# DLRM tower: ScalarE copies both column tiles of a product bank in one instruction

## The edit

ScalarE copies a whole bank of products at once, over partitions 0 to 117 (`SPAN`), the ten unused partitions between the halves among them. So that these hold something, it first writes both banks from `ident`, and TensorE's first products wait for that. ScalarE also copies every group of turned features. VectorE copies neither, and the two semaphores of each kind become one.

```diff
+    SPAN = P // 2 + TWO
...
-        def gram_copy(copy, t, kb, half):
-
-            mine, at = slice(half * HALF, half * HALF + TWO), kb * GB
-            return copy(cells[mine, t % 2, :, at:at + GB],
-                        ps_gram[(GBANKS * t + kb) % 2][mine, 0:GB * TWO].rearrange("p (i c) -> p c i", i=GB))
...
             def store_cells(t):
-                sp.wait_ge(gram_out_a, GBANKS * (t + 1))
-                sp.wait_ge(gram_out_v, GBANKS * (t + 1))
+                sp.wait_ge(gram_out, GBANKS * (t + 1))
...
                 if n >= 2:
-                    wait_turned(*turn_list[n - 2])
+                    pe.wait_ge(turn_out, n - 1)
...
                 n = GBANKS * t + kb
+                if n == 0:
+                    pe.wait_ge(gram_clear, 2)
                 if n >= 2:
-                    pe.wait_ge(gram_out_a, n - 1)
-                    pe.wait_ge(gram_out_v, n - 1)
+                    pe.wait_ge(gram_out, n - 1)
...
                 act.wait_ge(gram_ready, GBANKS * t + kb + 1)
-                gram_copy(copy, t, kb, 0).then_inc(gram_out_a, 1)
+                copy(cells[0:SPAN, t % 2, :, kb * GB:(kb + 1) * GB],
+                     ps_gram[(GBANKS * t + kb) % 2][0:SPAN, 0:GB * TWO].rearrange("p (i c) -> p c i", i=GB)).then_inc(gram_out, 1)
+
+            def clear_gram(n):
+
+                for at in range(0, GB * TWO, P):
+                    end = min(at + P, GB * TWO)
+                    last = copy(ps_gram[n][:, at:end], ident[:, 0:end - at])
+                last.then_inc(gram_clear, 1)
...
+            act.wait_ge(const_ready, CONSTS)
+            for n in range(2):
+                clear_gram(n)
             take_ids(0, 0)
...
-                if kind == "turn" and not turned_by_dve(*what):
+                if kind == "turn":
                     take_turned(*what)
...
-                elif kind == "turn" and turned_by_dve(*what):
-                    take_turned(*what)
-                elif kind == "gram":
-                    take_gram(*what)
```

More of the change, by code:

```diff
@@ L297, in build @@
         turn_out = sem("turn_out")
-        turn_out_v = sem("turn_out_v")
         hot_ready = sem("hot_ready")
@@ L301, in build @@
         look_out = sem("look_out")
+        gram_clear = sem("gram_clear")
         gram_ready = sem("gram_ready")
-        gram_out_a = sem("gram_out_a")
-        gram_out_v = sem("gram_out_v")
+        gram_out = sem("gram_out")
         stored = [sem(f"stored{n}") for n in range(2)]
@@ L339, in turned_from @@
             return of.rearrange("d (r n) b -> d b r n", n=run)
[L341 to L346, removed]
         def looked_up_to(c, u, tiles):
@@ L484, in _ @@
         def _(pe):
[L485 to L491, removed]
             def turn_group(t, q):
@@ L537, in gram_bank @@
                 if kb == 0:
-                    pe.wait_ge(turn_out, turns_to(t + 1) - turns_by_dve(t + 1))
-                    if t > 1:
-                        pe.wait_ge(turn_out_v, turns_by_dve(t + 1))
+                    pe.wait_ge(turn_out, turns_to(t + 1))
                     pe.wait_ge(look_out, units_to(t // TILES + 1))
                 n = GBANKS * t + kb
+                if n == 0:
+                    pe.wait_ge(gram_clear, 2)
                 if n >= 2:
-                    pe.wait_ge(gram_out_a, n - 1)
-                    pe.wait_ge(gram_out_v, n - 1)
+                    pe.wait_ge(gram_out, n - 1)
                 for i in range(GB):
@@ L564, in mlp_product @@
                         else:
-                            pe.wait_ge(turn_out, turns_to(NT) - turns_by_dve(NT))
+                            pe.wait_ge(turn_out, turns_to(NT))
                     elif n <= MLP_GROUPS * (CHUNKS - 2):
@@ L758, in make_hot @@
                                         accum_out=found[0:VP, n % OH_BUFS:n % OH_BUFS + 1]).then_inc(hot_ready, 1)
[L760 to L764, removed]
             def split_w1(n, k):
@@ L794, in split_slice @@
                                         x_hi[0:KR, k, :].bitcast(F32), ALU.subtract).then_inc(x_ready, 1)
-            def take_turned(t, q):
-                dve.wait_ge(turn_ready, turns_to(t, q + 1))
-                nc.vector.tensor_copy(turned_to(t, q), turned_from(t, q)).then_inc(turn_out_v, 1)
             dve.wait_ge(const_ready, CONSTS)
```

## What the kernel has to compute

```python
e = jnp.stack([tbl_0[ids[:, 0]], ..., tbl_25[ids[:, 25]]], axis=1)
combined = jnp.concatenate([dense_output[:, None, :], e], axis=1)
interactions = jnp.einsum('bfd,bgd->bfg', combined, combined)
iu, ju = jnp.triu_indices(27, k=1)
z = jnp.concatenate([dense_output, interactions[:, iu, ju]], axis=1)
h = jnp.concatenate([z, dense_output], axis=1)
h = jnp.maximum(h @ W_top1 + b_top1, 0.0)     # 607 x 512
h = jnp.maximum(h @ W_top2 + b_top2, 0.0)     # 512 x 256
y = h @ W_top3                                # 256 x 1
```

## Baseline

| | before |
|---|---|
| median of three runs | 400.39 us |
| profiled execution, its own time | 401.14 us |
| its span | 399.3 us |
| TensorE busy | 358.2 us (90%) |
| VectorE busy | 282.0 us (71%) |
| ScalarE busy | 176.8 us (44%) |
| GpSimd busy | 268.7 us (67%) |
| chain that ended last | PE 69%, POOL 18%, issue 6%, ACT 5%, DVE 0% |

### Its profile

The page is one execution under the profiler, slowest core; times in us unless marked ns, Lnnn a source line. Parts: engine busy times, 40 slices in busy tenths (PEclk is TensorE's granted clock), DMA queues, the critical chain, the costliest instruction groups (busy, mean ns, idle before and its releaser), DMA issues.

```text
span 399.3 us, 10297 instructions
## 1 busy us (share of the span) xinstructions
PE 358.2 (90%) x4130; PEld 324.9 (81%) x4130; DVE 282.0 (71%) x775; ACT 176.8 (44%) x321; POOL 268.7 (67%) x284
## 2 busy tenths in 40 slices
PE   1598796988999899989999899989999899987877
PEld 0587685888989899889989799789998799886865
DVE  3699799989857896489847897489847896563010
ACT  3553354444434543455325543455424553356223
POOL 6777777777777777777777777777777777730000
PEclk9998998999999999999999999999999999999889
DMA  7991354153113521144112431134112431132300
GB/s 197 260 210 49 94 179 104 54 124 109 48 53 93 115 81 53 54 116 119 54 54 91 99 97 51 53 105 126 54 53 90 102 97 54 54 84 65 69 7 0
DMA packets 43447, 35.66 MB, mean 89 GB/s; under 512 B 32820, under 2 KB 35524, under 8 KB 43400
## 3 DMA queue, kind: packets, MB, share of 16 engines
q1 hardware_dynamic: 34408, 16.76, 17.2%
q0 software_dynamic: 8832, 18.11, 15.9%
q10 hardware_dynamic: 160, 0.14, 0.1%
HBM read 29.00 MB, written 5.98 MB: 88 GB/s over the span
## 4 chain that ended last, share of the span: by engine, by line
PE 69%; POOL 18%; issue 6%; ACT 5%; DMA 1%; DVE 0%; ACTq 0%; POOLq 0%
PE ps_hot L530 28%; POOL rows L479 18%; PE ps_gram L550 12%; PE ps_mlp L579 10%; PE ps_mlp L585 6%; PE ps_turn L502 6%; ACT x L610 2%; PE ps_mlp L589 2%; PE ps_ids L515 2%; PE ps_ids L579 1%; ACT hidden L694 1%; PE ps_ids L585 1%; PE ps_turn L579 1%; ACT hidden L696 1%; DMA rows<-in_tbl,idx 1%
## 5 line engine op out<-in xcount | busy, mean ns | idle before, releaser
L479 POOL DMA_INDIRECT rows<-in_tbl,idx x276 | 267.8, 970 | 84.9 <-issue 82.0
L756 DVE TENSOR_SCALAR_CACHE_REDUCE onehot<-ids_b,row_no 125x512 fp32r<-125x512 f32 (+1 forms) x326 | 208.4, 690 | 46.0 <-PE ps_hot L530 41.6
L530 PE MATMUL ps_hot<-onehot,tab_hi 125*128 125x256 f32 x588 | 173.1, 321 | 18.4 <-DVE onehot L756 18.4
L530 PE MATMUL ps_hot<-onehot,tab_lo 125*128 125x256 f32 x588 | 154.0, 287 | 0.0
L530 PEld LDWEIGHTS ps_hot<-onehot,tab_hi 125*128 125x128 f32 x588 | 114.6, 195 | 32.2 <-DVE onehot L756 11.3
L530 PEld LDWEIGHTS ps_hot<-onehot,tab_lo 125*128 125x128 f32 x588 | 115.6, 197 | 0.3
L550 PE MATMUL ps_gram<-x 128*54 128x54 f32 x2048 | 60.6, 215 | 10.7 <-ACT x L610 9.7
L550 PEld LDWEIGHTS ps_gram<-x 128*54 128x54 f32 x2048 | 55.2, 130 | 17.2 <-ACT x L610 10.4
L366 DVE COPY cells<-ps_gram 54x432 f32<-54x432 f32 x64 | 39.1, 610 | 35.1 <-PE ps_gram L550 32.5
L610 ACT ACTIVATE x<-ps_turn 128x512 f32<-128x512 f32 (+1 forms) x68 | 45.5, 674 | 36.4 <-PE ps_turn L502 36.2
L610 ACT ACTIVATE cells<-ps_gram 54x432 f32<-54x432 f32 x64 | 33.6, 525 | 47.2 <-PE ps_gram L550 44.5
(11 more groups left out here) (62 smaller groups left out, 224.5 us busy)
## 6 DMA issues: line engine op xcount, KB each, us to landing
gram_scratch<-cells SPq DMA_DIRECT2D x64, 91.1 KB
rows<-in_tbl,idx POOLq DMA_INDIRECT x276, 3.5
pairs<-gram_scratch SPq DMA_DIRECT2D x96, 26.0 KB
x<-in_tbl SPq DMA_DIRECT2D x3, 448.0 KB
rows<-in_r_dense_output SPq DMA_DIRECT2D x16, 64.0 KB
w<-in_tbl SPq DMA_DIRECT2D x2, 448.0 KB
hidden<-in_W_top SPq DMA_DIRECT2D x3, 234.0 KB
cells<-in_tbl SPq DMA_DIRECT2D x1, 560.0 KB
```

What stands on the lines that cost most here:

```text
L479: pool.indirect_dma_start(rows[:, t % 2, row_slot[f], :], None, tables[f - 1], bass.IndirectOffsetOnAxis(ap=idx[:, t, f - 1:f], axis=0)).t ...
L530: last = nc.tensor.matmul(ps_hot[unit % 2][:, j, :], tab[0:VP, s, :], onehot[0:VP, n % OH_BUFS, j, :], start=(s == 0 and part == 0 and j = ...
L756: nc.vector.tensor_scalar(onehot[0:VP, n % OH_BUFS, 0:many, :], ids_b[0:VP, unit % IDS_BUFS, 0:many, :], row_no[UNIT_STEPS[u]][0:VP, s:s + ...
```

## On the chip

Change in run time: -1.4%.

| | before | after |
|---|---|---|
| median | 400.26 us (4 runs, 399.64 to 401.27) | 394.66 us (4 runs, 393.71 to 396.97) |
| profiled execution, its own time | 401.14 us | 393.96 us |
| its span | 399.3 us | 392.1 us |
| VectorE busy | 282.0 us | 236.5 us |
| ScalarE busy | 176.8 us | 186.8 us |

The change makes the kernel faster: the ratio is 0.9862, 95% interval 0.9825 to 0.9898, or 5.6 us of the median.

The account below looks back on a forecast made before the run. TensorE bounds the kernel from about 97 us, GpSimd's gathers before. Bank release (0.7 us less) and last store (0.1 less), against the later lookup copy (0.7 more), gave 0.1 to 0.2 us less: 400.2 us, range 398.9 to 401.4.

Parts of the forecast that it names:

- The step that failed: Between 97 and 346 us, TensorE has no wait on VectorE left, so VectorE's 48 us of copies lie off the path.
- The bank's earlier release: Where TensorE waits for a product bank, five times in the long stretch, some three in the tail: 85 ns less, about 0.7 us.
- The fourth turn copy ahead of the lookup copy: On ScalarE before even tiles' first products: lookup copy starts 0.1 us later, seven times, 0.7 us; if wholly ahead, 4.8 us more.
- ScalarE's copy over 118 partitions: ScalarE's product copy stays near 525 ns, since its 432 elements per partition stay and only partitions grow from 54.
- The first 97 us: The chain runs along GpSimd's gathers, so VectorE time saved there only lengthens TensorE's wait for their data.

## Looking back

### Why the prediction was wrong

The prediction was no change, 400.2 us with a range of 398.9 to 401.4. Measured were 394.66 us against 400.26, a ratio of 0.9862 (0.9825 to 0.9898).

**The main cause.** VectorE's copies of the even tiles' products cost it its lead over TensorE (the time by which one-hot columns are ready before TensorE takes them), and TensorE then took its lookup steps at VectorE's pace. A step on two tables holds VectorE for 0.667 us and TensorE for about 0.475. With four one-hot buffers the program lets VectorE work at most three steps ahead. In an even tile four copies of 0.64 us each (from the start of one to VectorE's next instruction) used up that lead: right behind the fourth, TensorE took columns 0.06 us after they were ready, where it is 1.29 us after the change. The next nine steps lie between transposes, where TensorE too needs about 0.71 us a step, so VectorE hardly regained it. Then came seven steps in a row, and from the third on TensorE got its columns one step at a time: 28 matmuls took 4.23 us before and 3.55 after, and nearly the same in all five such chunks. That is 0.68 of the 1.08 us that a chunk gained.

Divided by tile, the copies show that this is the cause. When VectorE kept the copies of the odd tiles alone, those 28 took 3.55 us and the kernel 395.69 us; when it kept those of the even tiles alone, they took 4.21 us and the kernel 399.69, the kernel before being at 400.20 on that chip. When VectorE only waited at the old places, without copying, the kernel took 395.00 us against 401.22 for the kernel before on another chip, so it was the work and not the waiting.

**The step that failed.** The prediction said that no wait of TensorE on VectorE was left in the long stretch, so that VectorE's 48 us lay off the path and were worth nothing. VectorE's product copies of the even tiles were worth 0.88 us a chunk (45.25 to 44.37; the turn copies, moved in that run too, made 0.05 of it when moved alone). The list of waits has indeed no such row, not even when asked for these seven steps alone, because a step's wait was too short to show: a matmul is recorded as 0.28 us long while the next can start after 0.12, so a pause of less than the difference lies under the record of the matmul before. What the profile did show was the pace: 28 matmuls in 4.23 us, 0.151 each, beside 8 of the same matmuls in 0.95 us, 0.119 each, elsewhere in the same chunk. The busy share of TensorE, 43.89 of 45.25 us, counted the paced steps as work; after the change it was 42.82 us of 44.17 for the same matmuls.

The Trainium skill, "Perfetto Trace Analysis", section "Identifying the Most-Contended Engine", says that matmul busy time is not a good measure of how close TensorE is to its roofline, because matmuls are pipelined, and names the FLOPs reached and the busy share of the weight loads instead. The trace agrees: in the seven steps matmul busy is 100% in both kernels, weight loads 3.62 of 4.23 us (86%) before and 3.42 of 3.55 (96%) after.

**The bank's earlier release: right mechanism, too small.** The prediction gave 85 ns for each of eight waits, about 0.7 us in all. With the odd tiles' banks alone copied whole, a chunk took 45.01 us instead of 45.25, and the 128 products of the odd tile 3.44 us instead of 3.62 (166.14 to 169.76 before): 0.18 to 0.24 us a chunk. Over the six odd tiles in which the trace before has this wait, that makes 1.1 to 1.4 us, an estimate; the time itself does not show it clear of noise (399.69 us, ratio 0.9986, 0.9955 to 1.0017). The size was wrong because the waits did not become 85 ns shorter but went: before, the weight loads of an odd tile's third bank waited 0.17 us (at 167.99) and the second 64 products took 1.81 us where the first took 1.74; after, no such wait is listed.

**The fourth turn copy ahead of the lookup copy: no cost.** The prediction charged 0.1 us in each of seven tiles. From the start of the fourth transposes to the first products it was 2.47 us before and 2.45 after, since the lookup copy starts 0.56 us after the added copy, where the prediction counted 0.65. The turn copies were without effect altogether: moving them alone to ScalarE gave 400.69 us, ratio 0.9979 (0.9951 to 1.0007).

**ScalarE's copy over 118 partitions: as predicted.** It took 531 ns, the half copy 525.

**The first 97 us: as predicted in kind.** They stay paced by the gathers. In the profiled executions of the two kernels GpSimd's 72nd gather began at 96.29 and at 95.27 us, but with the products half of the change alone, which took 394.86 us, at 96.33. Of the 7.2 us between the two spans about 1 us is therefore most likely scatter and no effect of the change.

### What to carry to other kernels

When one engine feeds another step by step, compare the pace of both in every stretch: the time from one step's start to the next, against the same instructions where they run freely. A stretch in which the consumer is busy without a pause and advances at the producer's pace is bound by the producer, though no wait is listed. Work taken from the producer is worth most where a long row of steps at the consumer's own speed follows before the lead can be rebuilt: here 32 copies were worth 0.88 us a chunk and the other 32, of the same length, 0.24, most of it from the earlier release of the bank.

### What the runs showed of the hardware that was not expected

An instruction of VectorE with two inputs in SBUF held up gathers of GpSimd. In the run where VectorE subtracted a broadcast SBUF tile from itself 64 times, into a buffer that nobody reads, 19 gathers between 97 and 346 us began 0.12 to 0.21 us behind such an instruction, and they took 1.22 to 1.31 us instead of 0.94 to 0.95. The timeline of that run, start us, us, instruction:

```profile
315.77 0.95 POOL L467 DMA_INDIRECT rows<-in_tbl,idx  x1 [0.30 <-issue]
...
316.83 0.60 DVE L786 TENSOR_TENSOR idle<-ident 54x432 bf16<-54x432 f32 x1 [0.46 <-PE ps_gram L529]
317.02 1.23 POOL L467 DMA_INDIRECT rows<-in_tbl,idx  x1 [0.30 <-issue]
...
320.04 0.60 DVE L786 TENSOR_TENSOR idle<-ident 54x432 bf16<-54x432 f32 x1
320.16 1.30 POOL L467 DMA_INDIRECT rows<-in_tbl,idx  x1 [0.30 <-issue]
```

Both longer gathers end 0.82 us after the instruction ends (318.25 after 317.43, 321.46 after 320.64), though they began at different points of it. A gather that had begun before the instruction kept its 0.94 us (at 314.52, the instruction at 314.97).

The kernel before has the effect too, once a chunk, where VectorE subtracts for the layers' input: its instruction of 0.95 us began at 147.80 us, and the gather that began at 148.33 took 1.24 us and also ended 0.82 us after it.

VectorE's copies from PSUM did no such thing: in the kernel before, a gather that began 0.14 us behind one (132.07 behind 131.93) took 0.95 us. Nor did the one-hot steps, which read SBUF too (a gather at 144.58, 0.12 us behind one, took 0.94).

The slower gathers are the likely reason why that run came to 406.81 us, but that was not tried. TensorE waited 3.4 us for gathered data before 104 us, where the 72nd gather began at 99.42 us, and 4.3 us behind 331 us; in between it did not wait for any.

The Trainium skill, "SBUF — State Buffer", section "SBUF: two separate sides", says that VectorE and GpSimd share a pair of SBUF ports as an exclusive lock, taken by VectorE operations with two SBUF inputs too, against a GpSimd operation that reads SBUF, and that the one that starts first keeps the other out. The longer gathers fit that. The other direction is not seen: the instruction at 314.97 took its 0.60 us although a gather had begun at 314.52. No run here tells the port from another cause.
